# Product-key expert layer on eight cores: one-hot factors stored contiguously, the low half of the split product subtracted by TensorE in PSUM, and the transposed indices in the similarities' bank

**Trace summary.** How to read it: one execution, slowest core, us unless ns; L and a number is a source line. 1 busy time by engine, 2 the same in 40 slices (tenths; PEclk the granted TensorE clock), 3 DMA queues, 4 the chain that set the end, 5 groups by cost and what they waited for, 6 DMA issues and landing times. The chain is left out here.

```text
span 2891.6 us, 64274 instructions; the slowest of 8 cores (2882.6 to 2891.6 us)
## 1 busy us (share of the span) xinstructions
PE 2473.1 (86%) x24984; PEld 1875.9 (65%) x24984; DVE 2469.3 (85%) x7272; ACT 1350.0 (47%) x2362; POOL 216.5 (7%) x196
## 2 busy tenths in 40 slices
PE   4489999999999999995899875899999897959996
PEld 3278888888888888892456553688888893432223
DVE  7899999999999999955898847999999966658874
ACT  3444444444444444444666532454444442024672
POOL 2200000000000000001343330000000000001000
PEclk9699999999999999997999986799999998977998
DMA  8201000000000000001000014000000001021101
GB/s 218 90 33 63 6 6 6 5 5 6 6 6 6 5 6 6 2 2 51 1 1 1 1 51 141 3 6 5 6 6 6 2 2 30 1 70 47 42 22 42
DMA packets 63678, 72.94 MB, mean 25 GB/s; under 512 B 30928, under 2 KB 55568, under 8 KB 61968
## 3 DMA queue, kind: packets, MB, share of 16 engines
q1 hardware_dynamic: 63376, 68.84, 8.2%
HBM read 49.64 MB, written 19.19 MB: 24 GB/s over the span
## 5 line engine op out<-in xcount | busy, mean ns | idle before, releaser
L601 PE MATMUL peer0b_psX<-peer_keyout,peer0b_GP 128*128 128x256 f16 x3072 | 398.6, 282 | 68.2 <-DVE peer0b_GP L739 68.2
L584 PE MATMUL peer0b_psO<-peer_yTp,peer_keyin 128*128 128x128 f16 x6144 | 387.2, 220 | 0.0
L584 PEld LDWEIGHTS peer0b_psO<-peer_yTp,peer_keyin 128*128 128x128 f16 x6144 | 367.2, 98 | 20.0 <-issue 4.0
L601 PEld LDWEIGHTS peer0b_psX<-peer_keyout,peer0b_GP 128*128 128x128 f16 x3072 | 298.6, 102 | 110.7 <-DVE peer0b_GP L739 73.6
L687 ACT ACTIVATE peer0b_G<-peer0b_psO 128x512 f32<-128x512 f32 x256 | 154.2, 602 | 450.8 <-PE peer0b_psO L584 450.5
L615 PE MATMUL peer0b_psA<-peer0b_right,peer0b_left 128*128 128x64 f16 x4096 | 295.3, 241 | 31.5 <-DVE peer0b_right L761 31.0
L615 PEld LDWEIGHTS peer0b_psA<-peer0b_right,peer0b_left 128*128 128x128 f16 x4096 | 261.0, 117 | 37.6 <-DVE peer0b_right L761 37.0
L601 PE MATMUL peer1b_psX<-peer_keyout,peer1b_GP 128*128 128x256 f16 x1536 | 198.6, 281 | 28.3 <-DVE peer1b_GP L739 28.3
L673 ACT ACTIVATE peer0b_GP<-peer0b_G 128x512 f16<-128x512 f32 x256 | 160.0, 625 | 128.2 <-DVE peer0b_G L732 127.7
L732 DVE TENSOR_TENSOR peer0b_G<-peer0b_G,peer0b_A 128x512 f32<-128x512 f32 x256 | 175.2, 684 | 25.4 <-ACT peer0b_G L687 25.1
L584 PE MATMUL peer1b_psO<-peer_yTp,peer_keyin 128*128 128x128 f16 x3072 | 196.5, 221 | 0.0
(11 more groups left out here) (440 smaller groups left out, 4649.7 us busy)
## 6 DMA issues: line engine op xcount, KB each, us to landing
peer_yTp<-yT_scratch SPq DMA_DIRECT2D x48, 128.0 KB, 2.1
all_x<-in_x SPq DMA_DIRECT2D x4, 1024.0 KB, 12.6
peer0a_raw<-in_key_inT SPq DMA_DIRECT2D x16, 256.0 KB, 4.2
yT_scratch<-peer0a_yTh SPq DMA_DIRECT2D x16, 256.0 KB, 4.6
peer0b_G<-in_key_out SPq DMA_DIRECT2D x16, 256.0 KB, 3.6
keys_scratch<-peer_keyin SPq DMA_DIRECT2D x2, 2048.0 KB, 7.9
keys_scratch<-peer_keyout SPq DMA_DIRECT2D x2, 2048.0 KB, 7.5
peer_keyin<-keys_scratch SPq DMA_DIRECT2D x2, 2048.0 KB, 13.7
```

What stands on the lines that cost most here:

```text
L584: mm = pe.matmul(psO[:, g % 2, j * P:(j + 1) * P], keyin[:, kp, at:at + P], yTp[:, t % RT, yp, h, :], start=(h == 0 and n == 0), stop=(h = ...
L601: mm = pe.matmul(psX[:, k, 0:D], GP[:, g % RING, gp, j * P:(j + 1) * P], keyout[:, kp, jj * D:(jj + 1) * D], start=(jj == 0 and n == 0), s ...
```

**Starting point.**

| of the kernel before | |
|---|---|
| time, median of three runs | 2897.96 us |
| the profiled execution, its own time | 2893.64 us |
| its span on the slowest core (cores 2882.6 to 2891.6) | 2891.6 us |
| busy over the span: PE, DVE, ACT | 2473.1, 2469.3, 1350.0 us |
| busy from 400 to 900 us (inside peer0): PE | 462.09 us of 500 |
| DVE in the same stretch | 481.05 us of 500 |
| ACT in the same stretch | 246.38 us of 500 |
| granted TensorE clock in the same stretch | 0.96 of full speed |
| start of the instruction at line 785, once a tile | 32 times from 96.3 to 1200.2 us (peer0), 16 times from 1778.8 to 2292.5 us (peer1) |

**Task.**

```python
x = x + 0.5 * _L0_ffn_ref(_layernorm(x), gamma, beta, w_q, keys, key_in, key_out)      # peer0
x = x + _L0_attn_ref(...)
x = x + 0.5 * _L0_ffn_ref(_layernorm(x), ...)                                          # peer1
...
def _L0_ffn_ref(inputs, gamma, beta, w_q, keys, key_in, key_out):   # h = 8 heads, nk = 64, ne = 4096 experts, k = 8
    q = (batch_norm(x) @ w_q.T)...
    s, i = top_k(einsum('pbnhd,hkpd->pbnhk', q, keys), k)           # two sets of 64 keys for each head
    scores, pk = top_k(all_scores, k)                               # the best 8 of 8 x 8 pairs
    idx = take_along_axis(all_idx, pk)                              # expert = ix * 64 + iy
    o = einsum('bnd,bnhkd->bnhk', inputs, key_in[idx])
    o = gelu(o) * softmax(scores)
    return einsum('bnhk,bnhkd->bnd', o, key_out[idx])
```

**Patch.** The product is written into the PSUM bank that held the activations; ScalarE rounds it from there, TensorE adds the rounded half times a negated identity into that bank (`subtract`, one matmul of 512 columns a group), and ScalarE copies the rest out as the low half. `low` leaves VectorE. The activations get three banks instead of two; the float16 bank of the transposes is gone and the transposes are written to the similarities' bank, with waits of the two on each other. The one-hot factors are stored token by token, all 128 left (or 64 right) entries side by side, instead of in blocks of four tokens; the left factor is one comparison against 0 to 127 instead of two against 0 to 63, so that one of the five index rows goes; ScalarE writes each transposed index four times in a row.

```diff
...
 wt = b.sb("wt", [P, HK])
-NC = 5
+NC = 4
+RUN = 4
 cat = b.sb("cat", [P, NC, 2, HK], F16)
-catT = b.sb("catT", [P, 2, NC, P // 2], F16)
+catT = b.sb("catT", [P, 2, NC, P // 2, RUN], F16)
 iota8 = b.sb("iota8", [P, K, 2 * HK], U16)
-MI = 4
-MB = HM // MI
-iota64 = b.sb("iota64", [P, NK, MI], F16)
-left = b.sb("left", [P, 2, MB, P, MI], F16)
-right = b.sb("right", [P, 2, 2, MB, 2 * NJ, MI], F16)
+iota128 = b.sb("iota128", [P, P], F16)
+left = b.sb("left", [P, 2, HM, P], F16)
+right = b.sb("right", [P, 2, 2, HM, 2 * NJ], F16)
 A = b.sb("A", [P, 2, NJ, P])
...
 GP = b.sb("GP", [P, RING, 2, JG * P], F16)
-psO = b.ps("psO", [P, 2, 512])
+neg_ident = b.sb("neg_ident", [P, P], F16)
+BANKS = 3
+psO = b.ps("psO", [P, BANKS, 512])
 psA = b.ps("psA", [P, 2, 512])
...
 psX = b.ps("psX", [P, 2, 512])
-psI = b.ps("psI", [P, 1024], F16)
+psI = psS[:].bitcast(F16)
...
 def has(t):
     return 0 <= t < NT
+def bank(t, g):
+    return psO[:, (NG * t + g) % BANKS, :]
+def before(t, g, back):
+    return divmod(NG * t + g - back, NG)
...
     def _(pool):
         pool.iota(iota8[:], [[1, K], [0, 2 * HK]], base=0, channel_multiplier=0)
-        pool.iota(iota64[:], [[1, NK], [0, MI]], base=0, channel_multiplier=0,
+        pool.iota(iota128[:], [[1, P]], base=0, channel_multiplier=0,
                   allow_small_or_imprecise_dtypes=True).then_inc(consts, 1)
         def step(t, i, k=None):
...
-            wait_count(pe, gelu_done, NG * t + g - 1)
+            wait_count(pe, parts_ready, NG * t + g + 1 - BANKS)
             for j in range(JG):
...
                     for n, (kp, yp) in enumerate(PASSES):
-                        mm = pe.matmul(psO[:, g % 2, j * P:(j + 1) * P], keyin[:, kp, at:at + P],
-                                       yTp[:, t % RT, yp, h, :], start=(h == 0 and n == 0),
-                                       stop=(h == DH - 1 and n == 2))
+                        mm = pe.matmul(bank(t, g)[:, j * P:(j + 1) * P], keyin[:, kp, at:at + P],
+                                       yTp[:, t % RT, yp, h, :], start=(j == 0 and h == 0 and n == 0),
+                                       stop=False, skip_group_check=True)
             mm.then_inc(o_done, 1)
+        def subtract(t, g):
+            if t == 0 and g == 0:
+                pe.wait_ge(neg_ready, 1)
+            pe.wait_ge(high_ready, NG * t + g + 1)
+            pe.matmul(bank(t, g), neg_ident[:], GP[:, g % RING, 0, :], start=False, stop=True,
+                      skip_group_check=True).then_inc(rest_ready, 1)
         def combine(t, g, k):
...
             for n in range(MQ):
-                mb, mi = divmod((q * MQ + n) % HM, MI)
+                m = (q * MQ + n) % HM
                 for part in range(2):
-                    mm = pe.matmul(psA[:, q % 2, n * 2 * NJ:(n + 1) * 2 * NJ], left[:, h, mb, :, mi],
-                                   right[:, h, part, mb, :, mi], start=(part == 0), stop=(part == 1))
+                    mm = pe.matmul(psA[:, q % 2, n * 2 * NJ:(n + 1) * 2 * NJ], left[:, h, m, :],
+                                   right[:, h, part, m, :], start=(part == 0), stop=(part == 1))
             mm.then_inc(built, 1)
         def similarities(u, s):
...
             wait_count(pe, sim_copied, 2 * u + s)
+            wait_count(pe, catT_ready, u - LEAD + 3)
             cols = slice(s * 512, (s + 1) * 512)
...
             wait_count(pe, catT_ready, u)
+            wait_count(pe, sim_copied, 2 * min(u - 2 + LEAD, NT))
             for n in range(NC):
...
                     similarities(t + LEAD, g // 5)
+                if has(before(t, g, 1)[0]):
+                    subtract(*before(t, g, 1))
         run(pe, step)
+        subtract(NT - 1, NG - 1)
         for g in range(NG - LAG, NG):
...
             wait_count(act, prod_used, NG * t + g - RING + 1)
-            act.activation(GP[:, g % RING, 0, :], G[:, g % RING, :], ACT.Copy).then_inc(high_ready, 1)
+            act.activation(GP[:, g % RING, 0, :], bank(t, g), ACT.Copy).then_inc(high_ready, 1)
+        def low(t, g):
+            act.wait_ge(rest_ready, NG * t + g + 1)
+            act.activation(GP[:, g % RING, 1, :], bank(t, g), ACT.Copy).then_inc(parts_ready, 1)
         def step(t, i, k=None):
...
                 split_high(t, g)
+                if has(before(t, g, 2)[0]):
+                    low(*before(t, g, 2))
                 if t == 0 and g == 0 and SPLIT_KEYS:
...
                     act.wait_ge(o_done, NG * t + g + 1)
-                    wait_count(act, parts_ready, NG * t + g - RING + 1)
-                    act.activation(G[:, g % RING, :], psO[:, g % 2, :], ACT.Gelu, scale=1 / KS
+                    wait_count(act, prod_ready, NG * t + g - RING + 1)
+                    act.activation(G[:, g % RING, :], bank(t, g), ACT.Gelu, scale=1 / KS
                                    ).then_inc(gelu_done, 1)
-                if g > 0 and has(t):
-                    high(t, g - 1)
-                if g == 0 and has(t - 1):
-                    high(t - 1, NG - 1)
+                if has(before(t, g, 1)[0]):
+                    high(*before(t, g, 1))
                 if g == 2 and has(t + 2):
...
                         src = psI[64 * s:64 * s + 64, 0:NC * P].rearrange("p (n s m) -> p n s m", n=NC, s=2)
-                        ins = act.activation(catT[64 * s:64 * s + 64, k, :, :], src[:, :, s, :], ACT.Copy)
+                        ins = act.activation(catT[64 * s:64 * s + 64, k, :, :, :],
+                                             src[:, :, s, :].unsqueeze(3).broadcast_to([64, NC, P // 2, RUN]),
+                                             ACT.Copy)
                     ins.then_inc(catT_ready, 1)
...
         high(NT - 1, NG - 1)
+        low(NT - 1, NG - 2)
+        low(NT - 1, NG - 1)
...
     def _(dve):
...
                 dve.wait_ge(A_ready, NG * t + NG)
-            dve.tensor_tensor(G[:, g % RING, :], G[:, g % RING, :],
+            dve.tensor_tensor(bank(t, g), G[:, g % RING, :],
                               A[:, k, g * JG:(g + 1) * JG, :].rearrange("p j n -> p (j n)"),
...
-        def low(t, g):
-            dve.wait_ge(high_ready, NG * t + g + 1)
-            dve.tensor_tensor(GP[:, g % RING, 1, :], G[:, g % RING, :], GP[:, g % RING, 0, :], ALU.subtract
-                              ).then_inc(parts_ready, 1)
         def factors(u, h, stage, k):
             ms = slice(h * HM, (h + 1) * HM)
-            count = iota64[:].unsqueeze(1).broadcast_to([P, MB, NK, MI])
-            def row(n):
-                return catT[:, k, n, ms].rearrange("p (b i) -> p b i", i=MI).unsqueeze(2).broadcast_to([P, MB, NK, MI])
+            def cells(ap):
+                return ap.rearrange("p m (c r) -> p m c r", r=RUN)
+            def count(width):
+                return (iota128[:, 0:width].rearrange("p (c r) -> p c r", r=RUN).unsqueeze(1)
+                        .broadcast_to([P, HM, width // RUN, RUN]))
+            def row(n, width):
+                return catT[:, k, n, ms, :].unsqueeze(2).broadcast_to([P, HM, width // RUN, RUN])
             if stage == 0:
...
                 wait_count(dve, built, NG * (u - 1) + (NG // 2) * (h + 1))
-                dve.tensor_tensor(left[:, h, :, 0:NK, :], count, row(0), ALU.is_equal)
-                dve.tensor_tensor(right[:, h, 0], count, row(2), ALU.is_equal)
+                dve.tensor_tensor(cells(left[:, h]), count(P), row(0, P), ALU.is_equal)
             elif stage == 1:
-                dve.tensor_tensor(left[:, h, :, NK:P, :], count, row(1), ALU.is_equal)
+                dve.tensor_tensor(cells(right[:, h, 0]), count(NK), row(1, NK), ALU.is_equal)
             elif stage == 2:
                 dve.drain()
-                dve.tensor_tensor(right[:, h, 1], right[:, h, 0], row(4), ALU.mult)
+                dve.tensor_tensor(cells(right[:, h, 1]), cells(right[:, h, 0]), row(3, NK), ALU.mult)
             else:
                 dve.drain()
-                dve.tensor_tensor(right[:, h, 0], right[:, h, 0], row(3), ALU.mult).then_inc(factors_ready, 1)
+                dve.tensor_tensor(cells(right[:, h, 0]), cells(right[:, h, 0]), row(2, NK), ALU.mult
+                                  ).then_inc(factors_ready, 1)
         def picks(u, g):
...
                                          in1=twice(upper[:, 0, :]), op0=ALU.mult, op1=ALU.add)
-                dve.scalar_tensor_tensor(out=cat[:, 2, :, :], in0=upper[:], scalar=-float(NJ),
+                dve.scalar_tensor_tensor(out=cat[:, 1, :, :], in0=upper[:], scalar=-float(NJ),
                                          in1=twice(ixy[:, 1, :]), op0=ALU.mult, op1=ALU.add)
...
                 for n in range(2):
-                    weighted(cat[:, 3, n, :].rearrange("p (k h) -> p k h", h=H))
-                dve.tensor_scalar(cat[:, 1, :, :], cat[:, 0, :, :], -float(NK), None, ALU.add)
+                    weighted(cat[:, 2, n, :].rearrange("p (k h) -> p k h", h=H))
                 dve.drain()
```

(11 more changed lines are left out.)

**Forecast.** VectorE was taken to bound the kernel before, TensorE after: 34.1 us of work, up to 0.6 less, about 0.4 for waits and clock, 34.2 us a tile; 120 us saved over 48 tiles gave 2778 us, range 2740 to 2840.

**After the run.** Run time went down by 6.7%.

| | before | after |
|---|---|---|
| time, median of four runs each | 2896.85 us | 2712.56 us (2711.5 to 2713.62) |
| ratio, 95% interval | | 0.9335 (0.9286 to 0.9383) |
| the profiled execution, its own time | 2893.64 us | 2712.67 us |
| its span on the slowest core (all cores) | 2891.6 us (2882.6 to 2891.6) | 2710.6 us (2703.4 to 2710.6) |
| start of the instruction that writes the exponential's input, once a tile, last of peer0 | 1200.2 us | 1083.2 us |

The two medians by themselves divide to 0.936, inside the interval. From the start, peer0 has gained 117 us when it comes to its last tile, and peer1 another 54.8 us from its first to its last (513.7 against 458.9 us).

A forecast was written before the change was run, and what follows sets the result against it.

The forecast's parts named there:

- VectorE bounded the layer and the low half was what TensorE waited for: Expert layers: VectorE busy 481 of 500 us; its low half ends TensorE's 30.4 us idle before the combining matmuls.
- VectorE would fall to about 30.5 us a tile: VectorE in the expert layers: losing the low half takes some 5 us of its 35.3 busy us a tile.
- The forecast's own terms: VectorE's busy time a tile: 35.3 us, less eight low halves of at most 0.68 us each.
- some 24 were forecast: ScalarE's busy time a tile: eight copies and longer index copies add roughly 6 us on 18, far from full.
- TensorE then sets the pace: TensorE in the expert layers after the change: 32.4 us a tile plus 1.7 for eight subtractions, 34.1 us.
- at most 0.6 for the contiguous factors: TensorE's building matmuls: contiguous factors may save up to 0.6 us, as they run at 61 ns against the experts' 56.
- the full TensorE that the prediction described: TensorE as the engine setting the pace in the expert layers, 34.1 us of work in a tile of 34.2 us.
- 0.4 us a tile would be left for waits: TensorE's tile: about 0.4 us allowed for remaining waits and lower clock, giving 34.2 us a tile.
- the prediction's case for a slower kernel: TensorE's eight subtractions each wait about 0.6 us for Gelu, product, rounding: 38.9 us a tile, some 3004 us; slower, chance 0.06.
- 2.5 us a tile make 120 us for 48 tiles: Two expert layers: each of 48 tiles gets 2.5 us shorter, 120 us in all; ramps and remaining program stay.

**Why the prediction was right in kind and too small in size.**

The main cause of the measured 184 us: before the change VectorE (busy 481 of 500 us inside the layer) and, close behind it, TensorE (32.4 us of work in a tile of 36.7) bound the layer, and the change eased both. It took from VectorE the subtraction that makes the product's low half (the product less its float16 rounding), 8 a tile, and it halved the time of the building matmuls, those by which TensorE multiplies the one-hot factors into A.

| | kernel | a tile, 400 to 900 us |
|---|---|---|
| neither | 2895.4 us | 36.7 us |
| the contiguous factors alone | 2868.2 us | 36.5 us |
| the low half moved alone | 2822.0 us | 34.6 us |
| both | 2712.6 us | 32.4 us |

Apart the two are worth 27 and 73 us, together 183.

**That VectorE bounded the layer and the low half was what TensorE waited for: right.** With the contiguous factors alone TensorE had 4.1 us a tile less to do, and the kernel gained only 0.95%: VectorE stayed at 480 of 500 us, and TensorE's waits for it rose from 36.5 to 85.7 us between 400 and 900 us.

**That VectorE would fall to about 30.5 us a tile: right.** After the change it is busy 469.9 us in 500, over 15.4 tiles 30.5 us. (The forecast's own terms, 35.3 less 8 times 0.68, give 29.9; 4.8 us went, not 5.4.) The product cost 694 ns into PSUM against 684 into SBUF. ScalarE has 354.5 us in 500, 23.0 us a tile, where some 24 were forecast.

**That TensorE then sets the pace, with 34.1 us of work a tile less at most 0.6 for the contiguous factors: wrong, and this is the step that failed.** The prediction capped the gain of the building matmuls at 0.6 us a tile, because they ran at 61 ns and the matmuls of the experts' activations at 56. The experts' matmuls move 128 columns, the build's 64; the comparison that was made holds the wrong bound. The other matmuls of the same kernel show the right one: 56 ns for 128 columns, 109 for 256, 0.215 us for 512, which is the column count over 2.4 GHz and 2 to 3 ns more, and so about 29 ns for 64. At 61 ns the build stood out by a factor of two, and its operands were the only ones with a step in them. After the change it takes 0.47 us for 16, 29 ns each: 4.1 us a tile less, not 0.6, and TensorE's work is 8 * (1.34 + 0.47 + 1.31 + 0.22) + 3.0 + 0.2 = 29.9 us (activations, build, combine and subtraction in eight groups, then similarities and transposes). With the low half moved alone, where the build keeps its 61 ns, a tile took 34.6 us and TensorE was busy 493.6 of 500 us, the full TensorE that the prediction described. The Trainium skill (TensorE: Matmul & The Clock Gate, Back-to-back issue gap) gives N / 2.4 + 2.5 ns from one isolated warm matmul of N columns to the next, which for 64 columns makes an estimate of 29.2 ns. The contiguous build agrees with 29 ns, though each of its matmuls has a weight load of its own.

So TensorE does not set the pace after the change; VectorE still does. Its 30.5 busy us a tile come with 1.3 us of short gaps between its instructions that no other engine ended (500 us less 469.9 busy and 9.9 of waiting, over 15.4 tiles), which makes 31.8 of the 32.4 us. Before, such gaps were 1.4 us a tile, and VectorE waited 0.4 us in 500.

**Which operand it is.** With the kernel after, and only the build's 64-column moving operand (the right factors, which stream through) read at a step of four float16 elements, its matmuls took 59 ns and the kernel 2811.0 us; with only the weights (the left factors) read so, 32.5 ns and 2725.3 us. So 98 us hang on the moving operand and 13 on the weights. In both, A is computed from mixed factors, while the count and shapes of all instructions stay.

**That 0.4 us a tile would be left for waits: too small, which kept the gain from being larger still.** A tile takes 32.4 us over 29.9 of TensorE's work: 1.45 us are waits for ScalarE's rounding ahead of the subtraction and 0.76 waits for the factors ahead of the build. This is ScalarE's timeline around TensorE's wait in one tile of the kernel after (start us, us):

```profile
507.18 1.28 ACT L743 ACT_TABLE_LOAD   x1
508.47 0.26 ACT L743 ACTIVATE peer0b_ex<-peer0b_expo 128x64 f32<-128x64 f32 x1
508.63 0.58 ACT L749 ACTIVATE peer0b_sim<-peer0b_psS 128x512 f32<-128x512 f32 x1
509.11 0.59 ACT L701 ACTIVATE peer0b_GP<-peer0b_psO 128x512 f16<-128x512 f32 x1
509.72 1.28 ACT L717 ACT_TABLE_LOAD   x1
511.01 0.60 ACT L717 ACTIVATE peer0b_G<-peer0b_psO 128x512 f32<-128x512 f32 x1
511.51 0.59 ACT L696 ACTIVATE peer0b_GP<-peer0b_psO 128x512 f16<-128x512 f32 x1
```

The product of this group was written to PSUM from 506.66 us on, but its rounding stands in ScalarE's order behind two table loads of 1.28 us and the next Gelu, and starts at 511.51; TensorE's subtraction waits 1.50 us, until 512.15. Before the change no matmul of the next group stood behind this rounding: TensorE needed the two halves only for the combining matmuls, three groups later. That TensorE would wait in its order for this chain was the prediction's case for a slower kernel, 0.6 us in each of eight subtractions; it came true in one of eight, at 1.5 us. With the exponential replaced by a copy, so that no table is loaded, the kernel took 2683.0 us in a single execution, 29.6 us less. The wait at the subtraction fell from 22.4 to 0.2 us between 400 and 900 us, and VectorE, busy 478.7 of these 500 us and waiting for no other engine, held TensorE at the build's factors instead, 23.8 us in place of 11.7.

**That 2.5 us a tile make 120 us for 48 tiles: too generous.** From 400 to 900 us a tile became 4.3 us shorter, 48 times that is 205 us, and the kernel gained 184. With the low half moved alone it became 2.1 us shorter, 48 times that is 101 us, and the kernel gained 73. The stretch overstates the mean tile: from the first to the last tile of peer0 the exponential's input starts every 35.6 us before and every 31.8 after. This error, and the waits, worked against the one in the build; the miss of 65 us is what was left of the three.

**The clock moved in favour.** In the stretch from 400 to 900 us the granted clock was 0.96 before and is 1.00 after. TensorE waited about as much in sum, 36.5 us before and 34.1 after, but its longest wait was 2.4 us before and is 1.5 after. In the kernel before one loss can be seen: after 2.39 us of waiting the 12 combining matmuls took 2.74 us at a granted clock of 0.50, the level of 1.2 GHz, where they otherwise take 1.49.

```profile
526.78 1.50 PE L584 MATMUL peer0b_psO<-peer_yTp,peer_keyin 128*128 128x128 f16 x24
528.12 1.16 PE L615 MATMUL peer0b_psA<-peer0b_right,peer0b_left 128*128 128x64 f16 x16
531.67 2.74 PE L601 MATMUL peer0b_psX<-peer_keyout,peer0b_GP 128*128 128x256 f16 x12 [2.39 <-DVE peer0b_GP L739]
```

With the low half moved alone the longest wait was 0.5 us and the clock 1.00 as well, with the contiguous factors alone 3.0 us and 0.95. What the clock is worth in the 184 us no run separates. Before the change VectorE was the full engine and waited 0.4 us in 500, so that a faster TensorE alone could have given it little.

Not tried: the third activation bank and the shared bank of the transposes by themselves. They came with the low half in every kernel here. The trace of the kernel before speaks against a gain from a third bank alone, since TensorE was not idle before the matmuls that need the bank:

```profile
L584 PE MATMUL peer0b_psO<-peer_yTp,peer_keyin 128*128 128x128 f16 x2616 | 164.3, 219 | 0.0
```

**What to carry to other kernels.**

Compare the start-to-start time of a row of matmuls with other rows of the same kernel at their own column counts; a group at twice the time that its columns lead one to expect is a finding, and a step in its moving operand, the cause here, is the first suspect. When two engines are both nearly full in a stage (here 481 and 462 of 500 us), add up the work of the second before sizing the relief of the first, and the work of the first again after it: the halves of a change that eases both can be worth more together (here 183 us) than apart (27 and 73), and the first engine can remain the bound. Work that moves onto an engine in the middle of a chain also takes over that engine's place in line: look for its table loads and for what stands ahead of it.

**What the runs showed of the hardware.**

- A moving operand of 64 float16 columns read at a step of 4 elements (8 bytes) cost 59 ns a matmul, contiguous 29 ns; weights of 128 columns read at the same step cost 32.5 ns against 29, and both together 61. The Trainium skill (SBUF — State Buffer, Door 1: The DMA port swizzle, in its note on 16-byte lines) says that one can stride 8 bf16 elements, 2 bytes each, for free. For a moving operand of float16, as wide as bf16, these runs measured otherwise at a step of 4, and the measurement decides.
- VectorE wrote a product of 128x512 float32 to PSUM in 694 ns and to SBUF in 684 ns, so that moving it cost nearly nothing. Its comparisons and multiplications of the factors, with each value read four times side by side, took 1217 to 1226 ns for 2048 float16 elements, against 1217 to 1225 in blocks of four tokens before, and 2286 ns for one comparison of 4096 elements in place of two of 1217 and 1218.
- A load of ScalarE's function table took 1.28 us, twice a tile, and the next instruction started right behind it (a load from 507.18 us, the exponential at 508.47).
